# A wait for each chunk's gathers on GpSimd's queue, in the three attention passes of a graph network stack

## The chip, the cores and the metric

One core of one Trainium2 chip runs the whole program in one launch. The metric is the device time of that core in microseconds (us); lower is better. Engines are called TensorE (PE), VectorE (DVE), ScalarE (ACT), GpSimd (POOL) and SyncE (SP).

## The reference

The program is a stack of four graph layers, each followed by a feed-forward layer, over 6250 nodes with 256 features and 100000 edges sorted by destination. Three of its steps are graph attention: the first graph layer of its kind has 8 heads, the last layer has two of them with 4 heads. Each computes, for every edge, a weight from its source and destination, and sums the weighted rows of the sources into the destination:

```python
e = alpha_s[src] + alpha_d[dst]
e = jnp.where(e > 0, e, NEG_SLOPE * e)
emax = jax.ops.segment_max(e, dst, n)
w = jnp.exp(e - emax[dst])
wsum = jax.ops.segment_sum(w, dst, n)
att = w / wsum[dst]
out = jax.ops.segment_sum(att[:, :, None] * h[src], dst, n)
```

Two other graph steps sum source rows with no attention: one over 256 features, one over 64.

## The kernel before, in words

`gather_pass` does one such edge step. It is called five times, with these prefixes in the names of its tiles: `g` for the three attention passes (8, 4 and 4 heads, so H is 8 or 4), `g2p` (256 features, H = 0) and `gcnp` (64 features, H = 0). Between them lie phases of other work, each closed by a barrier of all engines (line 46).

The edges are cut into 56 chunks of 1792 (NC = 56): 128 partitions by J = 14 edges. GpSimd fetches the source rows of a chunk with 14 indirect DMAs, one for each j, each of 128 rows (line 717). They go into one of R = 4 slots of the tile `rows`, and all 14 add 16 to the semaphore `got[s]` of that slot. GpSimd's program is written out straight, with no loop. Before it fills a slot again it waits on `used`, which TensorE raises twice a chunk when its sums over the slot's rows are done (line 992): that is the only wait in GpSimd's loop, and it lets GpSimd run up to four chunks ahead.

The other engines work chunk by chunk. VectorE waits on `got[s]` in `start()` ahead of line 755 (`left`), a turn earlier than the rows are weighted; then come scans over the edges, forward (757, 762) and backward (769, 774), with four small transposes on TensorE between them (line 949), the exponents' arguments (778 to 791), and the multiplication of the rows by their weights in two halves (line 798). ScalarE makes the exponentials (907 to 910) and the one-hot matrices `hot` (882, 886) with which TensorE sums the rows into a window of 128 destinations (992), copies the window out (916) and prepares the shift matrix (894). TensorE shifts the window to its tiles (954) and VectorE adds it into `agg` (805). In a pass without heads TensorE is the engine that waits on `got[s]`.

SyncE loads `inj` and `reset` in blocks of 2 chunks (8 heads) or 4 chunks (4 heads), each time when `used` says that a block is done.

Waits of the other phases that the prediction uses: line 545, 1364 and 2193 are GpSimd's indirect DMAs that scatter rows after VectorE's lines 590, 1571 and 2264; line 2694 is a gather that follows GpSimd's own line 2690.

Of the kernel before, what the change touches and what calls it, by code (L numbers as in the profile page):

```python
# [20 lines left out]
J = 14  # L21
# [328 lines left out]
R = 4  # L350
# [273 lines left out]
def gather_pass(nc, g, name, table, width, heads=0, inject=None, begun=False):  # L624

    H = heads
# [5 lines left out]
    with Phase(nc, name) as ph:  # L632
# [14 lines left out]
        got = [ph.sem(f"got{s}") for s in range(R)]  # L647
# [43 lines left out]
        with nc.Block() as block:  # L691
            @block.sync
            def _(sp):
                def load(b, s):
                    chunks = bass.ds(b * B, B)
                    sp.dma_start(inj[:, s, :, :, :].rearrange("p c j q -> p (c j q)"),
                                 inject.rearrange("(p e) q -> p (e q)", p=P)[:, bass.ds(b * (B * J * Q), B * J * Q)]).then_inc(side[s], 16)
                    sp.dma_start(reset[:, s, :, :, :].rearrange("q c a p -> q (c a p)"),
                                 g.resets_dram[chunks, :, :].rearrange("(o c) a p -> o (c a p)", o=1).to_broadcast([Q, B * 2 * P])).then_inc(side[s], 16)
                if H:  # L700
                    for s in range(2):
                        load(s, s)
                    with sp.Fori(0, NC // (2 * B) - 1) as i:
                        for s in range(2):
                            sp.wait_ge(used, 2 * (2 * B * i + B * s + B - 1) + 4)
                            load(2 * i + 2 + s, s)

            @block.gpsimd
            def _(gp):
                nc.gpsimd.iota(base_i[:, :], [[P, NT + 1]], base=0, channel_multiplier=0).then_inc(seq, 1)  # L710
                for c in range(NC):
                    s = c % R
                    if c >= R:
                        gp.wait_ge(used, 2 * (c - R) + 4)
                    for j in range(J):
                        at = c * J + j
                        gp.indirect_dma_start(rows[:, s, j, 0:width + H], None, table, bass.IndirectOffsetOnAxis(g.src_idx[:, at:at + 1], 0)).then_inc(got[s], 16)  # L717

            @block.vector
            def _(dv):  # L720
# [924 lines left out]
def l3_gnn(nc, g, p):  # L1645
    gcn_table(nc, g, "gcn", p["W_gcn"])
    gather_pass(nc, g, "gcnp", g.table64, 64)
    turned_norm(nc, g, "n0", "gcn", p["b_gcn"], p["g0"], p["beta0"], heads=4, w=p["W1"], table_of=(p["a_src1"], p["a_dst1"]), table=g.table4, inject=g.inject4)
    gather_pass(nc, g, "g2", g.table4, D, 4, g.inject4)
    turned_norm(nc, g, "n1", "gat", p["b1"], p["g1"], p["beta1"], elu=True, heads=4, own_table=g.table4,  # L1650
                w=p["W2"], table_of=(p["a_src2"], p["a_dst2"]), table=g.table4, inject=g.inject4)
    gather_pass(nc, g, "g3", g.table4, D, 4, g.inject4)
    turned_norm(nc, g, "n2", "gat", p["b2"], p["g2"], p["beta2"], elu=True, heads=4, own_table=g.table4)
# [1450 lines left out]
```

## Time and profile before

| what | us |
|---|---|
| three timed runs: median (lowest to highest) | 8527.77 (8526.87 to 8529.27) |
| the profiled execution's own time | 8529.27 |
| its span, first to last instruction | 8527.5 |
| GpSimd busy in the three attention passes, of line 717 | 2238.3 |
| idle just before these instructions | 717.6 |
| VectorE's line 755 waiting for the gathers, in 147 of 168 chunks | 365.3 |

The profiled execution is the slowest of the three timed runs; 1.8 us of its time lie outside its span. An engine's busy time leaves out waits and the issue of instructions, so the 717.6 us of idle time belong to line 717 as much as the 2238.3 us do.

### The profile page before, as it was taken

The page shows a single profiled execution, that of the slowest core. Times are in us where ns is not written, and L with a number is a line of the kernel's source. Part 1 is how long each engine was busy: PE and PEld are TensorE (multiplying, and loading weights), DVE is VectorE, ACT ScalarE, POOL GpSimd, SP SyncE. Part 2 cuts the span into 40 slices and gives each one's busy share as a digit, 9 for nine tenths or more (in the row PEclk, how much of TensorE's full clock was granted, in tenths as well). Part 3 has the DMA queues.
Part 4 walks back from the last instruction along what each step waited for, and adds up shares of the span by engine and source line. Part 5 has one row for each costly group of instructions (what it writes and reads, how often), then busy time and mean ns, then how long its engine had stood idle before and what let it go on. Part 6 is the DMA issues. An engine that isn't in the chain of part 4 may idle for free. (4 is left out here: it accounts for less than half of the span.)

```text
span 8527.5 us, 99058 instructions
## 1 busy us (share of the span) xinstructions
PE 5287.1 (62%) x21044; PEld 3982.8 (47%) x21045; DVE 3825.3 (45%) x9108; ACT 3279.2 (38%) x7862; POOL 4613.8 (54%) x4841
## 2 busy tenths in 40 slices
PE   3269935777744555568954443556777577777596
PEld 2156634554433444445643333335555455556464
DVE  5643385777770000054540000256666566666354
ACT  0042303444434333334533333234443344445353
POOL 5021105777736777632217777677776677773421
PEclk9569956777776777769965555567777777776698
DMA  2144412444423333332221111134443344442323
GB/s 59 74 158 175 161 35 79 117 116 116 116 58 112 104 104 104 91 101 68 63 81 27 26 26 26 46 105 110 110 110 95 92 111 111 111 111 73 117 63 128
DMA packets 414772, 786.94 MB, mean 92 GB/s; under 512 B 117865, under 2 KB 267467, under 8 KB 407667
## 3 DMA queue, kind: packets, MB, share of 16 engines
q0 software_dynamic: 208304, 507.09, 21.6%
q1 hardware_dynamic: 196486, 236.49, 8.8%
q10 hardware_dynamic: 9532, 39.01, 1.1%
q14 instruction: 369, 3.02, 0.1%
q8 instruction: 81, 1.33, 0.1%
HBM read 600.84 MB, written 187.29 MB: 92 GB/s over the span
## 5 line engine op out<-in xcount | busy, mean ns | idle before, releaser
L717 POOL DMA_INDIRECT g_rows<-table,src_idx x2352 | 2238.3, 952 | 717.6 <-issue 717.0
L992 PE MATMUL g_p_win<-g_rows,g_hot 128*128 128x264 f32 (+1 forms) x4704 | 1523.3, 482 | 44.4 <-issue 41.3
L992 PEld LDWEIGHTS g_p_win<-g_rows,g_hot 128*128 128x128 f32 x4704 | 1083.7, 242 | 310.7 <-issue 92.2
L882 ACT ACTIVATE g_hot<-iota,near 128x128 f32<-128x128 f32 x2352 | 720.6, 386 | 436.3 <-PE g_p_win L992 389.3
L717 POOL DMA_INDIRECT g2p_rows<-rows,src_idx x784 | 751.4, 958 | 239.0 <-issue 239.0
L717 POOL DMA_INDIRECT gcnp_rows<-table,src_idx x784 | 750.4, 957 | 239.3 <-issue 239.3
L798 DVE TENSOR_TENSOR g_rows<-g_rows,g_p_w 128x1792 f32<-128x1792 f32 x336 | 679.1, 2021 | 27.0 <-ACT g_rows L910 2.7
L2337 POOL DMA_INDIRECT back<-e_y,e_idx x210 | 205.8, 980 | 706.4 <-DVE e_idx L2428 542.0
L949 PE MATMUL g_p_turn<-slide,g_a 128*8 128x128 f32 (+1 forms) x168 | 60.9, 362 | 730.8 <-DVE g_a L757 730.8
L901 ACT ACTIVATE g_resets_f<-fwd_reset 128x112 f32 (+3 forms) x168 | 54.9, 327 | 1177.9 <-DVE g_b L769 1066.0
L805 DVE TENSOR_TENSOR agg<-agg,g2p_p_out 128x256 f32 x112 | 42.1, 418 | 960.7 <-PE g2p_p_out L954 960.7
L805 DVE TENSOR_TENSOR agg<-agg,gcnp_p_out 128x64 f32 x112 | 20.4, 221 | 976.2 <-PE gcnp_p_out L954 975.9
L992 PE MATMUL g2p_p_win<-g2p_rows,g2p_hot 128*128 128x256 f32 x1568 | 424.0, 437 | 54.1 <-DMA g2p_rows<-rows,src_idx 54.1
L954 PE MATMUL gcnp_p_out<-gcnp_win,gcnp_moved 128*128 128x64 f32 x224 | 62.0, 433 | 583.2 <-DMA gcnp_rows<-table,src_idx 582.8
L992 PEld LDWEIGHTS g2p_p_win<-g2p_rows,g2p_hot 128*128 128x128 f32 x1568 | 360.2, 230 | 124.1 <-issue 54.5
L2360 PE MATMUL e_p_h<-agg,e_xt 128*128 x840 | 399.0, 598 | 0.0
L2374 PE MATMUL e_p_y<-e_w2s,e_ht 128*128 x1680 | 397.6, 379 | 0.7 <-DVE e_ht L2417 0.7
L954 PE MATMUL g2p_p_out<-g2p_win,g2p_moved 128*128 128x256 f32 x224 | 114.8, 667 | 455.1 <-DMA g2p_rows<-rows,src_idx 454.6
L949 PEld LDWEIGHTS g_p_turn<-slide,g_a 128*8 128x8 f32 (+1 forms) x168 | 14.8, 88 | 742.1 <-issue 742.1
L992 PE MATMUL gcnp_p_win<-gcnp_rows,gcnp_hot 128*128 128x64 f32 x1568 | 346.2, 421 | 22.9 <-DMA gcnp_rows<-table,src_idx 22.9
L886 ACT ACTIVATE g_hot<-g_hot,ones 128x896 f32<-128x896 f32 x336 | 350.0, 1042 | 10.9
L992 PEld LDWEIGHTS gcnp_p_win<-gcnp_rows,gcnp_hot 128*128 128x128 f32 x1568 | 341.2, 333 | 23.0 <-issue 23.0
(737 smaller groups left out, 11016.7 us busy)
## 6 DMA issues: line engine op xcount, KB each, us to landing
g_rows<-table,src_idx POOLq DMA_INDIRECT x2352
expert_rows<-e_zero SPq DMA_DIRECT2D x28, 1332.5 KB
c_row<-back SPq DMA_DIRECT2D x35, 896.0 KB, 7.5
e_xin<-expert_rows SPq DMA_DIRECT2D x210, 130.0 KB, 2.1
expert_rows<-e_zero SPq DMA_DIRECT2D x13, 970.0 KB
back<-agg ACTq DMA_DIRECT2D x7, 1792.0 KB, 34.2
g_inj<-inject SPq DMA_DIRECT2D x56, 224.0 KB
g2p_rows<-rows,src_idx POOLq DMA_INDIRECT x784
```

The costliest lines, as they stand in the source:

```text
L717: gp.indirect_dma_start(rows[:, s, j, 0:width + H], None, table, bass.IndirectOffsetOnAxis(g.src_idx[:, at:at + 1], 0)).then_inc(got[s], 16)
L798: V.tensor_tensor(x, x, weight[:, js, :].unsqueeze(3).to_broadcast([P, HALF, H, C]), ALU.mult).then_inc(weighed, 1)
L805: V.tensor_tensor(into, into, p_out[k][:, 0:W], ALU.add).then_inc(added, 1)
L882: last = nc.scalar.activation(hot[:, j, :], g.iota[:, :], ACT.Square, scale=-1.0, bias=g.near[:, bass.ds(c * J + j, 1)])
L886: nc.scalar.activation(ones, ones, ACT.Relu, scale=-1.0, bias=g.ones[:, 0:1]).then_inc(halves, 1)
L901: nc.scalar.activation(out[:, :, :], t[:, bass.ds(c * J, J)].unsqueeze(1).to_broadcast([P, q, J]), ACT.Identity).then_inc(spread, 1)
L949: nc.tensor.transpose(out, src, g.ident[0:rows_in, 0:rows_in]).then_inc(turned, 1)
L954: last = nc.tensor.matmul(p_out[k][:, 0:W], moved[:, s % 2, k * P:(k + 1) * P], win[:, :], start=True, stop=True)
L992: last = nc.tensor.matmul(p_win[:, 0:W], hot[:, j, :], rows[:, s, j, :], start=(j == 0), stop=(j == J - 1))
L2337: gp.indirect_dma_start(g.back, bass.IndirectOffsetOnAxis(idx[:, s:s + 1], 0), y[:, s, :], None, bounds_check=BACK - 1, oob_is_err=False). ...
L2360: last = nc.tensor.matmul(p_h[s % 2][:, :], xt[:, s % 2, k, :], w1s[:, of(at), k * F:(k + 1) * F].rearrange("p a f -> p (a f)"), start=(k ...
L2374: last = nc.tensor.matmul(p_y[s % 2][:, :], ht[:, s % 2, b, :], w2s[:, of(at), b * D:(b + 1) * D].rearrange("p a f -> p (a f)"), start=(b ...
```

## The change

After the 14 indirect DMAs of a chunk, GpSimd waits until all of that chunk's rows have landed, in the passes that have heads (H = 8 and 4). The two passes without heads are as before.

```diff
--- before.py
+++ after.py
@@ -715,6 +715,8 @@
                     for j in range(J):
                         at = c * J + j
                         gp.indirect_dma_start(rows[:, s, j, 0:width + H], None, table, bass.IndirectOffsetOnAxis(g.src_idx[:, at:at + 1], 0)).then_inc(got[s], 16)
+                    if H:
+                        gp.wait_ge(got[s], 16 * J * (c // R + 1))
 
             @block.vector
             def _(dv):
```

## Rows read from the trace of the kernel before

**Rows 1.** Costliest groups, of the page: busy us, mean ns | idle before, and its releaser.

```profile
L717 POOL DMA_INDIRECT g_rows<-table,src_idx x2352 | 2238.3, 952 | 717.6 <-issue 717.0
```

**Rows 2.** Waits of the whole span: us in total, times, longest us.

```profile
POOL g_rows L717 <- issue: 717.0, 2350, 0.6
...
POOL g_rows L717 <- PE g_p_win L992: 0.6, 2, 0.3
```

**Rows 3.** Line 717 over the whole span: duration ns min/median/max, first and last start.

```profile
L717 POOL DMA_INDIRECT g_rows<-table,src_idx x2352: 942/949/992, 1410.2 to 7710.9; - x196
...
L717 POOL DMA_INDIRECT gcnp_rows<-table,src_idx x784: 952/958/987, 4454.5 to 5442.7; - x196
```

**Rows 4.** Stretches inside the three passes: length, busy us (count) by engine, clock, DMA, GB/s.

```profile
1450.00:2390.00 940.00, 679.88 (x2255) 475.03 (x2256) 677.10 (x1502) 446.33 (x1230) 711.17 (x751) 0.74 0.43 116
5600.00:6540.00 940.00, 657.91 (x2236) 472.69 (x2235) 579.64 (x1490) 425.73 (x1225) 713.29 (x745) 0.73 0.41 110
6780.00:7710.00 930.00, 657.52 (x2233) 471.77 (x2232) 579.25 (x1485) 424.51 (x1224) 703.79 (x743) 0.74 0.41 111
```

**Rows 5.** Timeline of POOL, first pass, first gather, end of chunk 1, last gather: start, us.

```profile
1410.17 0.99 POOL L717 DMA_INDIRECT g_rows<-table,src_idx  x1 [0.59 <-issue]
...
1442.82 0.95 POOL L717 DMA_INDIRECT g_rows<-table,src_idx  x1 [0.30 <-issue]
1444.07 0.95 POOL L717 DMA_INDIRECT g_rows<-table,src_idx  x1 [0.30 <-issue]
1445.33 0.95 POOL L717 DMA_INDIRECT g_rows<-table,src_idx  x1 [0.30 <-issue]
...
1479.19 0.95 POOL L717 DMA_INDIRECT g_rows<-table,src_idx  x1 [0.30 <-issue]
...
2391.42 0.95 POOL L717 DMA_INDIRECT g_rows<-table,src_idx  x1 [0.30 <-issue]
```

**Rows 6.** Timeline of DVE, line 755 of chunks 1, 3 and 55, first pass.

```profile
1446.98 0.35 DVE L755 TENSOR_TENSOR g_p_v<-g_rows,g_p_v 128x112 f32<-128x112 f32 x1 [6.66 <-DMA g_rows<-table,src_idx]
...
1482.57 0.35 DVE L755 TENSOR_TENSOR g_p_v<-g_rows,g_p_v 128x112 f32<-128x112 f32 x1 [1.43 <-DMA g_rows<-table,src_idx]
...
2394.38 0.35 DVE L755 TENSOR_TENSOR g_p_v<-g_rows,g_p_v 128x112 f32<-128x112 f32 x1 [1.52 <-DMA g_rows<-table,src_idx]
```

**Rows 7.** Timelines of POOL and DVE, chunk 55 of the second pass and of the third.

```profile
6543.70 0.96 POOL L717 DMA_INDIRECT g_rows<-table,src_idx  x1 [0.30 <-issue]
...
6546.64 0.26 DVE L755 TENSOR_TENSOR g_p_v<-g_rows,g_p_v 128x56 f32<-128x56 f32 x1 [3.65 <-DMA g_rows<-table,src_idx]
...
7710.88 0.95 POOL L717 DMA_INDIRECT g_rows<-table,src_idx  x1 [0.30 <-issue]
...
7713.83 0.26 DVE L755 TENSOR_TENSOR g_p_v<-g_rows,g_p_v 128x56 f32<-128x56 f32 x1 [3.56 <-DMA g_rows<-table,src_idx]
```

**Rows 8.** Timelines: GpSimd's indirect DMAs right after a wait, and what they wait for.

```profile
663.20 0.45 DVE L2264 COPY_PREDICATED e_y<-e_bad,e_fill 128x256 f32<-128x256 int32 x1
664.50 1.02 POOL L2193 DMA_INDIRECT back<-e_y,e_idx  x1 [34.47 <-DVE e_y L2264]
...
1334.66 0.45 DVE L590 COPY t_row<-t_out 128x280 f32<-128x280 f32 x1 [4.34 <-PE t_out L476]
1335.97 1.01 POOL L545 DMA_INDIRECT inject<-t_row,t_idx  x1 [14.70 <-DVE t_row L590]
...
5483.53 0.44 DVE L1571 COPY agg<-n_out 128x268 f32<-128x268 f32 x1 [2.33 <-PE n_out L1436]
5484.84 1.01 POOL L1364 DMA_INDIRECT inject<-agg,first_edge  x1 [29.38 <-DVE agg L1571]
```

**Rows 9.** Timelines of DVE and ACT: a plain instruction right after a wait, first pass.

```profile
1452.32 0.39 DVE L769 TENSOR_TENSOR_SCAN g_b<-g_resets_b,g_p_v 128x112 f32<-128x112 f32 x1
...
1452.74 0.39 ACT L901 ACTIVATE g_resets_f<-fwd_reset 128x224 f32<-128x224 bf16 x1 [9.97 <-DVE g_b L769]
```

**Rows 10.** Line 2193 and its transfers, issue to landing, us.

```profile
L2193 POOL DMA_INDIRECT back<-e_y,e_idx x64: 969/978/1178, 664.5 to 1083.8; - x64
...
DMA to landing us min/median/max: 2.1/2.4/6.3
```

## The prediction

> **What bounds the kernel now.** I read the costliest groups first, because the change touches one line. There line 717 of the attention passes is the largest group of the whole program: 2352 indirect DMAs (3 passes, 56 chunks, 14 each), 2238.3 us busy and 717.6 us idle before them [rows 1]. The reader is to see that these add up to 2955.9 us, or 1.257 us for each gather, and that the idle time is laid to "issue", which means that no other engine held them up. The waits say it again: 717.0 us in 2350 of the 2352 cases are issue, and the wait that the loop does have, for TensorE's sums, is seen twice with 0.6 us in total [rows 2]. So inside a pass GpSimd never stops: it takes its 1.25 us for a gather, 14 of these for a chunk, and is never refused a slot.
>
> Then I asked whether that steady beat is what the passes wait for. The timeline has the first gather of the first pass at 1410.17 and the last at 2391.42 [rows 5], 783 intervals in 981.25 us, which is 1.253 us each and 17.54 us for a chunk. The other engines follow it: VectorE's line 755, the first that touches the rows, sat idle 1.43 to 6.66 us for the gathers in three chunks of that pass [rows 6] and over 3.5 us at the end of the other two [rows 7]. In the stretches by engine no other engine is full: TensorE is busy 680 of 940 us, VectorE 677 in the pass with 8 heads and 580 in those with 4, while GpSimd is at 711 and, with its 0.30 us of issue per gather (751 x 0.30 = 225 us), at 936 of 940 [rows 4]. Whatever is added between two gathers of GpSimd adds to the pass.
>
> **The change part by part.** It removes nothing and moves nothing. It adds one wait on GpSimd after each chunk's 14 gathers, 168 in all. Queued behind it on GpSimd is only the wait for a free slot, long satisfied, and the 14 gathers of the next chunk; for these waits VectorE (line 755), and behind it all the rest. No other queue is moved past. The last wait of each pass has no gather behind it: the other engines work on for some 15 us or more and the barrier waits for them, so it is hidden by them and costs 0. That leaves 3 x 55 = 165 waits.
>
> Each turns the gap between the last gather of a chunk and the first of the next into three parts.
>
> First, the landing: from the end of the 14th gather's instruction to the moment when all rows are there. VectorE waits for the same semaphore value today, so its line 755 shows it. Chunk 1: 1446.98 - (1444.07 + 0.95) = 1.96 us. Chunk 55 of the first pass: 2394.38 - 2392.37 = 2.01 [rows 5, 6]. Chunk 55 of the second pass 6546.64 - 6544.66 = 1.98, of the third 7713.83 - 7711.83 = 2.00 [rows 7]. Chunk 3 of the first pass is the long one of these with 1482.57 - 1480.14 = 2.43 [rows 5, 6]. I take 1.96, the shortest of these, since the transfers then share the DMA engines with less.
>
> Second, the restart: how long after its release GpSimd's first indirect DMA begins. In the stream this is not seen, as the next one is prepared while one runs. Where GpSimd waits for VectorE, it is: 664.50 - 663.65 = 0.85, 1335.97 - 1335.11 = 0.86, 5484.84 - 5483.97 = 0.87 us after the end of VectorE's instruction [rows 8]. ScalarE, released in the same way, begins 1452.74 - 1452.71 = 0.03 us after it [rows 9]. So GpSimd begins 0.86 - 0.03 = 0.83 us later than ScalarE would at one release; for VectorE, whose own start after a landing no row shows, I take 0.80 us.
>
> Third, what falls away: the 0.30 us of issue that stands before every gather now [rows 5].
>
> The sum for a wait is 1.96 + 0.80 - 0.30 = 2.46 us, and a chunk takes 17.54 + 2.46 = 20.0 us in place of 17.54. Then 165 x 2.46 = 406 us. I found nothing that gives any of it back: the other engines get more slack, which they don't need, and at the end of every pass VectorE stands waiting for the gathers already, so the work after the last gather is as long as before. Against the profiled execution's own 8529.3 us this is 8935; it is the highest of the three runs, 1.5 us over their median, so I say 8933 us against the median 8527.8.
>
> A page of the Trainium skill would have the landing shorter. Each scatter of line 2193 lands 2.4 us (median) after its issue [rows 10], of which the instruction itself is 0.98, so 1.4 us after its end, where line 755 shows 1.96 for the gathers. The Trainium skill ("DMA: Bandwidth & Descriptors", Anatomy of one DMA) puts a DMA of GpSimd at about 2.0 us plus its bytes over 436 GB/s; for 128 rows of 264 words that is an estimate of 2.3 us from issue, 1.36 after the end, near the scatter's row. By it the wait would cost 1.36 + 0.86 - 0.30 = 1.92 us and the change 317 us, 8845 in all. The sum above keeps to line 755.
>
> **The rivals.**
>
> *A shorter landing or restart, slower by 260 to 340 us.* The scatters of line 2193 are the nearest rows of one indirect DMA followed to its landing. With their 2.4 us: 2.4 - 0.98 + 0.86 - 0.30 = 1.98 us for a wait, 327 us, 8855. If instead the restart is hidden (the engine prepares its next gather while it waits), the cost is 1.96 - 0.05 = about 1.9 us, 315 us, 8843. Against the first speaks that VectorE is released only after 1.96 us today, against the second that no wait of GpSimd before an indirect DMA in rows 8 shows it.
>
> *A longer landing, slower by over 460 us.* Chunk 3 has 2.43 us. If every chunk were like it, a wait would cost 2.43 + 0.87 + 0.04 - 0.30 = 3.04 us (0.04 for a first gather of 0.99 us in place of 0.95 [rows 5]) and the change 502 us, 9030; if only the 55 of the first pass, with its wider and more frequent side loads: 55 x 3.04 + 110 x 2.50 = 442 us, 8970. For it speaks that the wait now exposes every delay of every landing; against it that 4 of the 5 lie within 0.05 us.
>
> *No change.* The wait would be hidden if GpSimd had room, that is if its next gather were held back by a slot (`used`) for over 2.5 us anyway. The waits show 0.6 us in all [rows 2]. So 8528, and hardly to be believed. That the wait finds its value reached at once, and so does nothing, would give the same; it stands directly behind the last issue, and the landing takes 1.96 us.
>
> *Faster.* The beat of 1.25 us might be back-pressure of the DMA queue rather than GpSimd's own work. Then 14 gathers that start on an emptied queue would go faster, and it decides from 2.46 / 14 = 0.18 us for each on: with 1.05 us a gather a chunk would take 14 x 1.05 + 2.46 = 17.2 us and the program 168 x 0.34 = 57 us less, 8471. Against it: the gathers of the pass with 64 features move a quarter of the bytes and take 958 ns against 949 [rows 3], the shortest of all 2352 is 942 ns, the first gathers of a pass, on an empty queue, are no faster (0.99), and the DMA engines are busy to 0.43 at most [rows 4].
>
> **How the numbers follow.** The forecast (slower by 340 to 460 us) has 0.84, the shorter landing or restart 0.08, the longer 0.04, no change 0.02, faster 0.02. The predicted time is the forecast's, 8933. The range takes the bounds of the two unknown prices: below the hidden restart and the scatters' landing, 8843, above the long landing in the first pass, 8970; I round these to 8844 and 8972. Times of this kernel agree within 0.03%, and about 0.2% (17 us) is what a measurement of it tells from no change. So slower 0.96, same 0.02, faster 0.02.
>
> **What would show it.** In the changed kernel line 717 of `g_rows` should keep its count and its 2238 us of busy time within some 10 us, while the idle time before it rises from 717.6 to about 1120 us, the new part laid to the DMA `g_rows<-table,src_idx` in 165 to 168 cases. Each first gather of a chunk should start about 2.8 us after the end of the last, and about 0.8 us after VectorE's line 755. The first gather of the first pass to its last should take 981 + 55 x 2.46 = 1117 us. TensorE, VectorE and ScalarE should keep their busy times and be idle longer, and the two passes without heads should be as long as before. I am wrong if gathers after the wait are shorter than 0.94 us, if the idle time grows by less than 300 us, or if the passes grow by less than GpSimd's idle time does, which would mean that they were not GpSimd's.

## The result and the profile after

The change made the kernel slower: 8829.1 us median (8825.4 to 8830.3, four runs) against 8527.8 us, a ratio of 1.0351 with a 95% interval of 1.0338 to 1.0364. The forecast was slower, by 405 us; it came out slower by 301 us. The direction and the place are those of the forecast, but the size is a quarter smaller than the forecast and the time lies below the range, whose lower end was 8844 us.

First the costliest groups of the page of the changed kernel (busy us, mean ns | idle before, releaser), to be set beside [rows 1]:

```profile
span 8819.6 us, 99217 instructions
...
L717 POOL DMA_INDIRECT g_rows<-table,src_idx x2352 | 2231.6, 949 | 1016.1 <-issue 667.1
```

The gathers themselves are as before (2231.6 us busy against 2238.3). The idle time before them rose from 717.6 to 1016.1 us. Both together grew by 3247.7 - 2955.9 = 291.8 us, and the span by 8819.6 - 8527.5 = 292.1 us: everything that the change cost is in this one group. The profiled execution of the changed kernel took 8821.4 us, somewhat less than its timed runs, so the traces speak of 292 us where the medians speak of 301.

The waits (us in total, times, longest), beside [rows 2]:

```profile
POOL g_rows L717 <- issue: 667.1, 2187, 0.6
...
DVE g_p_v L757 <- DMA g_rows<-table,src_idx: 656.9, 163, 10.2
...
POOL g_rows L717 <- DMA g_rows<-table,src_idx: 349.0, 165, 2.7
```

GpSimd has 165 waits for the gathers, as counted in the prediction, with 349.0 us, or 2.115 us each, where 0.305 us of issue stood (the issue time fell by 50 us, 165 x 0.305). VectorE's line 757 (755 before) now stands idle 656.9 us for the gathers in place of 365.3. It had the slack and didn't need it.

The timelines of POOL and DVE in the changed kernel, at the end of chunks 0, 1 and 2 of the first pass (start, us), beside [rows 5, 6]:

```profile
1410.53 0.99 POOL L717 DMA_INDIRECT g_rows<-table,src_idx  x1 [0.59 <-issue]
...
1426.85 0.95 POOL L717 DMA_INDIRECT g_rows<-table,src_idx  x1 [0.30 <-issue]
1429.77 0.35 DVE L757 TENSOR_TENSOR g_p_v<-g_rows,g_p_v 128x112 f32<-128x112 f32 x1 [3.09 <-DMA g_rows<-table,src_idx]
1429.93 0.94 POOL L717 DMA_INDIRECT g_rows<-table,src_idx  x1 [2.14 <-DMA g_rows<-table,src_idx]
...
1446.18 0.95 POOL L717 DMA_INDIRECT g_rows<-table,src_idx  x1 [0.30 <-issue]
1449.03 0.35 DVE L757 TENSOR_TENSOR g_p_v<-g_rows,g_p_v 128x112 f32<-128x112 f32 x1 [8.26 <-DMA g_rows<-table,src_idx]
1449.19 0.95 POOL L717 DMA_INDIRECT g_rows<-table,src_idx  x1 [2.06 <-DMA g_rows<-table,src_idx]
...
1465.45 0.94 POOL L717 DMA_INDIRECT g_rows<-table,src_idx  x1 [0.30 <-issue]
1468.33 0.35 DVE L757 TENSOR_TENSOR g_p_v<-g_rows,g_p_v 128x112 f32<-128x112 f32 x1 [4.26 <-DMA g_rows<-table,src_idx]
1468.49 0.94 POOL L717 DMA_INDIRECT g_rows<-table,src_idx  x1 [2.10 <-DMA g_rows<-table,src_idx]
...
2488.91 0.94 POOL L717 DMA_INDIRECT g_rows<-table,src_idx  x1 [0.30 <-issue]
```

Two things are to be read here. VectorE begins 1.97, 1.90 and 1.94 us after the end of the last gather (1429.77 - 1427.80 for the first), so the landing is what it was. And GpSimd's next gather begins 0.16 us after VectorE, three times out of three, where the prediction had 0.80 us. Over all 165 waits the middle value of this last time is 0.17 us, and that of VectorE's start after the 14th gather's end is 1.91 us (1.93 us in the kernel before). From the first gather of the pass to its last it is 1078.38 us in place of 981.25; 97.1 us by 55 is 1.77 us for a chunk in this pass.

The stretches inside the three passes (columns as in [rows 4]) show the other engines' work unchanged and thinner:

```profile
1450.00:2480.00 1030.00, 679.57 (x2236) 473.76 (x2237) 675.03 (x1495) 443.53 (x1222) 706.11 (x748) 0.72 0.39 106
5700.00:6740.00 1040.00, 662.95 (x2238) 475.65 (x2238) 581.97 (x1491) 428.27 (x1232) 713.18 (x747) 0.71 0.37 100
6960.00:8000.00 1040.00, 664.72 (x2264) 476.62 (x2264) 588.79 (x1510) 429.12 (x1237) 711.89 (x755) 0.72 0.37 100
```

GpSimd is busy 706 us of 1030 in the first pass, where it was 711 of 940.

So the question was why the restart costs 0.16 us here and 0.86 us in [rows 8]. Another view of the trace of before offers a reason. Line 1364 and lines 2192 and 2193 have entries of GpSimd's sequencer (POOLq) beside the scatter's own. The sequencer is the part of the engine that takes its instructions in order and waits on semaphores. Durations in ns, first and last start:

```profile
L2192 POOLq EVENT_SEMAPHORE  x64: 17/17/33632, 630.1 to 1083.0; - x64
L2193 POOLq MOVE  x64: 29/29/41, 663.7 to 1083.1; - x64
```
```profile
L1364 POOLq MOVE  x98: 29/29/29, 5484.0 to 6713.0; - x98
L1364 POOL DMA_INDIRECT inject<-agg,first_edge x98: 980/983/1695, 5484.8 to 6722.0; - x98
```

In both, a register instruction stands in front of the DMA and starts at once when VectorE is done (663.65, then 663.7; 5483.97, then 5484.0). The DMA follows 0.8 us later. At line 1364 the wait is on this MOVE; at 2193, as at 545, it is on a no-op of its own one line above (`gp.nop(nofuse=True)`, the EVENT_SEMAPHORE, one of which lasted 33.6 us). In the changed kernel nothing stands between the release and the gather: the wait for the landing is on the gather itself, and the older wait for `used`, now an instruction of its own (line 714), has long been passed. That gave two theories. **Theory A:** a DMA that carries its own wait is prepared before the release; one behind another instruction is prepared only after it. **Theory B:** a DMA's landing releases GpSimd faster than an engine does.

### The profile page after: what moved, and what is told of

Same layout as the page of the kernel before. It is cut to its first block and busy times, and to the rows that moved or that the text cites. A ratio compares the mean times of both kernels' runs of the same rounds, so it can differ in the third digit from the quotient of the medians.

```text
span 8819.6 us, 99217 instructions
## 1 busy us (share of the span) xinstructions
PE 5294.8 (60%) x21044; PEld 3990.4 (45%) x21045; DVE 3823.4 (43%) x9108; ACT 3278.3 (37%) x7862; POOL 4601.6 (52%) x4841
## 5 line engine op out<-in xcount | busy, mean ns | idle before, releaser
L717 POOL DMA_INDIRECT g_rows<-table,src_idx x2352 | 2231.6, 949 | 1016.1 <-issue 667.1
```

## The experiments

All change only lines of `gather_pass`; the rest is as before. GpSimd's wait between two chunks ("the gap") is the number that tells them apart. The kernel before, run again beside each experiment, took 8531.8 us beside the first, the third and those with 13 and 12 gathers waited for, and 8520.5 us beside the others.

**One instruction behind the wait.**

```diff
                     if H:
                         gp.wait_ge(got[s], 16 * J * (c // R + 1))
+                        nc.gpsimd.sem_inc(passed, 1)
```

> The changed kernel with one more instruction on GpSimd behind each of its 168 new waits, an increment of a semaphore that nobody reads, so that the wait no longer sits on the gather itself. Theory A (a gather that carries its own wait has been prepared before the release and begins some 0.2 us after it; a gather behind another instruction is prepared only after the release): the gap between two chunks grows from 2.11 us in the changed kernel to about 2.75 us, which is what the prediction had; 165 x 0.64 = 106 us more than the changed kernel, ratio to before about 1.048. Theory B (the short restart comes from the kind of releaser, a DMA instead of another engine): the gap stays at 2.1 to 2.2 us and the ratio at 1.035.

(`passed` is a semaphore of the pass that no engine waits on.) Measured: 8947.2 us, ratio 1.0488 (1.0470 to 1.0505). The costliest group, the wait, and the timelines of POOL and DVE at the end of chunk 0:

```profile
L718 POOL DMA_INDIRECT g_rows<-table,src_idx x2352 | 2237.7, 951 | 1135.9 <-issue 701.0
```
```profile
POOL g_rows L718 <- DMA g_rows<-table,src_idx: 434.9, 164, 3.4
```
```profile
1425.71 0.95 POOL L718 DMA_INDIRECT g_rows<-table,src_idx  x1 [0.30 <-issue]
1428.61 0.35 DVE L759 TENSOR_TENSOR g_p_v<-g_rows,g_p_v 128x112 f32<-128x112 f32 x1 [3.10 <-DMA g_rows<-table,src_idx]
1429.31 0.95 POOL L718 DMA_INDIRECT g_rows<-table,src_idx  x1 [2.66 <-DMA g_rows<-table,src_idx]
```

A wait is now 434.9 / 164 = 2.65 us, and the gather begins 0.70 us after VectorE (1429.31 - 1428.61) in place of 0.16. One cheap instruction (17 ns in the trace) lengthens the gap by 0.54 us each time, as theory A has it and theory B has not. A gap of 2.65 us is near the 2.76 us of the prediction (1.96 + 0.80). The total of 8947 us is near the forecast of 8933 in part by luck, because the instruction also brings something that nobody foretold. In every sixth chunk (8, 14, up to 50, in each pass) the second gather comes late:

```profile
1568.42 0.94 POOL L718 DMA_INDIRECT g_rows<-table,src_idx  x1 [2.65 <-DMA g_rows<-table,src_idx]
1570.96 0.95 POOL L718 DMA_INDIRECT g_rows<-table,src_idx  x1 [1.60 <-issue]
```

These 24 pauses of 1.6 us in place of 0.3 are 31 us, or a quarter of what this kernel costs over the changed one. They are there in all three kernels with an instruction behind the wait, at the same chunks, and in none in which the wait is on the gather or in which there is no wait. Their cause is open.

**The same instruction with no wait**, added to the kernel before.

```diff
                         gp.indirect_dma_start(...).then_inc(got[s], 16)
+                    if H:
+                        nc.gpsimd.sem_inc(passed, 1)
```

> The kernel before, with no added wait, but with an increment of an unread semaphore by GpSimd after each chunk's gathers in the three passes. Theory A says that an instruction between two gathers costs only when it has to wait, since otherwise the next gather is prepared while the last one runs: gaps stay at 0.30 us, ratio 1.000 (within 0.002). The rival (the 0.54 us that the same instruction cost behind the wait are its own price): 165 x 0.54 = 89 us, ratio 1.010.

Measured: 8518.4 against 8520.5 us, ratio 0.9998 (0.9989 to 1.0008), and the group is that of before:

```profile
L718 POOL DMA_INDIRECT g_rows<-table,src_idx x2352 | 2231.9, 949 | 717.3 <-issue 716.6
```

So the 0.54 us are not the instruction's own price. They appear only where it has been held by the wait, and so do the pauses.

**Another releaser.** GpSimd waits for VectorE's first instruction on the rows in place of the landing.

```diff
-                        gp.wait_ge(got[s], 16 * J * (c // R + 1))
+                        gp.wait_ge(att, len(ATT) * c + 2)
```

> The wait for the landing is replaced by a wait for VectorE's first instruction on the chunk's rows (attention step 'left'), which itself waits for the landing; it sits on the gather itself, and the releaser is an engine. Theory A: the gap between two chunks is VectorE's 1.91 us after the last gather, plus the instruction's 0.35 us (8 heads) or 0.26 us (4 heads), plus 0.15 to 0.2 us: 2.44 and 2.35 us; (2.14 + 2.05 + 2.05) x 55 = 343 us over before, ratio 1.040. Theory B: after an engine's release the gather begins 0.85 us later: 3.1 and 3.0 us, 2.75 x 165 = 454 us over before, ratio 1.053.

Measured: 8892.2 us, ratio 1.0423 (1.0406 to 1.0441). GpSimd's wait, and a chunk's end in the timelines of the second pass:

```profile
POOL g_rows L717 <- DVE g_p_v L757: 413.9, 165, 3.5
```
```profile
5750.22 0.96 POOL L717 DMA_INDIRECT g_rows<-table,src_idx  x1 [0.30 <-issue]
5753.12 0.26 DVE L757 TENSOR_TENSOR g_p_v<-g_rows,g_p_v 128x56 f32<-128x56 f32 x1 [5.75 <-DMA g_rows<-table,src_idx]
5753.65 0.95 POOL L717 DMA_INDIRECT g_rows<-table,src_idx  x1 [2.48 <-DVE g_p_v L757]
```

The gather begins 5753.65 - 5753.38 = 0.27 us after the end of VectorE's instruction, and not 0.85 us. It is 0.27 us at every one of the 165 waits. Theory B is out: an engine's release is about as quick as a landing's. The gap of 413.9 / 165 = 2.51 us is a little over the 2.38 us expected: 0.27 us stands where 0.15 to 0.2 was taken, and in some chunks VectorE came late (longest wait 3.5 us).

**Both together**, as the scatters of [rows 8] have them: wait for VectorE, and the increment behind it.

> GpSimd waits for VectorE's first instruction on the rows, and an increment of an unread semaphore stands behind the wait: both things that the scatters have from which the restart was taken. Theory A: in the passes with 4 heads the next gather begins 0.27 us (release by VectorE, wait on the gather) plus 0.54 us after the end of VectorE's instruction, 0.81 us, near the 0.86 us of those scatters; gap 1.92 + 0.26 + 0.81 = 3.0 us. If the two don't add, it stays between 0.3 and 0.6 us after it.

Measured in one run: 8992.7 us. The end of a chunk in the timelines of the second pass:

```profile
5727.22 0.96 POOL L718 DMA_INDIRECT g_rows<-table,src_idx  x1 [0.30 <-issue]
5730.13 0.26 DVE L759 TENSOR_TENSOR g_p_v<-g_rows,g_p_v 128x56 f32<-128x56 f32 x1 [3.74 <-DMA g_rows<-table,src_idx]
5731.18 0.95 POOL L718 DMA_INDIRECT g_rows<-table,src_idx  x1 [3.00 <-DVE g_carry L762]
```

Here it is 5731.18 - 5730.39 = 0.79 us after the end of VectorE's instruction: the two parts add to nearly the 0.85 to 0.87 us of [rows 8]. The middle value of all 165 is the same 0.79 us. (The trace names line 762 as the releaser; it is only the last VectorE instruction before the gather. The wait is on line 759's.)

**The scatters' own form.** A bounds check on each gather of all five passes.

```diff
-... bass.IndirectOffsetOnAxis(g.src_idx[:, at:at + 1], 0)).then_inc(got[s], 16)
+... bass.IndirectOffsetOnAxis(g.src_idx[:, at:at + 1], 0), bounds_check=NP - 1, oob_is_err=False).then_inc(got[s], 16)
```

> The changed kernel, with a bounds check on every gather of all five passes, as the scatters have it from which the restart was taken; a register instruction of its own then stands before each gather and takes the wait. Theory A: the gap between two chunks is 1.91 + 0.16 + 0.54 = 2.6 us or a little more, as with the semaphore increment, while within a chunk the gaps stay at 0.30 us. Theory B (kind of releaser): 2.1 us.

Measured in one run: 9143.2 us. First what the trace has of line 717 (durations in ns, then what GpSimd sat idle for: us, times), then the end of chunk 0 in the timelines:

```profile
L717 POOLq MOVE  x3920: 29/29/38, 1410.1 to 8314.5; - x196
L717 POOL DMA_INDIRECT g_rows<-table,src_idx x2352: 992/998/1049, 1410.9 to 8325.1; - x196
...
  DMA g_rows<-table,src_idx: 427.5, 163
```
```profile
1427.91 1.00 POOL L717 DMA_INDIRECT g_rows<-table,src_idx  x1 [0.30 <-issue]
1430.87 0.35 DVE L757 TENSOR_TENSOR g_p_v<-g_rows,g_p_v 128x112 f32<-128x112 f32 x1 [3.88 <-DMA g_rows<-table,src_idx]
1431.56 0.99 POOL L717 DMA_INDIRECT g_rows<-table,src_idx  x1 [2.65 <-DMA g_rows<-table,src_idx]
```

The same register instruction as with the scatters now stands before each gather (3920 times), and the waits are 427.5 / 163 = 2.62 us, as theory A has it. These instructions also record when the sequencer goes on to the next gather. Here they are at the end of chunk 0, in the stretches from 1430 to 1431 and from 1431 to 1432 us:

```profile
L717 POOLq MOVE  x1: 29/29/29, 1430.8 to 1430.8; - x1
L717 POOLq MOVE  x2: 29/29/29, 1431.3 to 1431.9; - x2
```

The MOVE that was held starts at 1430.8, that of the next gather at 1431.3, and the released gather itself only at 1431.56. So the sequencer is taken up by one gather for 0.5 us (0.52 us is the commonest distance of two MOVEs) before the engine begins it. That is the size of the 0.54 us, and where nothing holds the sequencer it happens while an earlier gather runs.

The run also shows a price that was not foretold: each gather is 50 ns longer (998 ns against the 949 of [rows 3]), and since all five passes live by GpSimd's beat, this gives an estimated 3920 x 0.05 = 196 us more.

**What is waited for.** The wait covers only the first 13, or the first 12, of a chunk's 14 gathers; the rest add to a semaphore `late[s]` of their own, for which VectorE waits as well. The diff is that for 13.

```diff
+        late = [ph.sem(f"late{s}") for s in range(R)]
+        OUT_ = 1 if H else 0
...
-                        gp.indirect_dma_start(...).then_inc(got[s], 16)
+                        gp.indirect_dma_start(...).then_inc(late[s] if j >= J - OUT_ else got[s], 16)
                     if H:
-                        gp.wait_ge(got[s], 16 * J * (c // R + 1))
+                        gp.wait_ge(got[s], 16 * (J - OUT_) * (c // R + 1))
...
-                        dv.wait_ge(got[s], c_uses(c, s, 16 * J))
+                        dv.wait_ge(got[s], c_uses(c, s, 16 * (J - OUT_)))
+                        dv.wait_ge(late[s], c_uses(c, s, 16 * OUT_))
```

> The wait is for 13 of the chunk's 14 gathers; the 14th has a semaphore of its own, for which VectorE alone waits. If the price is the time from the end of the gather waited for to its landing, less what GpSimd does meanwhile: the 13th has ended 1.25 us before the 14th, so 1.91 - 1.25 = 0.66 us are left, plus some 0.2 us of restart, a gap of 0.86 us in place of 0.30: 165 x 0.56 = 92 us over before, ratio 1.011. If the price is one of stopping as such (a fixed restart), the cost stays over 200 us.

> The wait is for 12 of the chunk's 14 gathers. The 12th has ended 2.51 us before the 14th, more than the 1.91 us of its landing, so the wait finds its value reached: gap 0.30 us, same as before, ratio 1.000 (within 0.002). If a wait costs something even when it is satisfied (the rival), 165 x its price shows here.

Measured: with 13 waited for 8655.7 us, ratio 1.0144 (1.0127 to 1.0160); with 12, 8537.7 us, ratio 1.0006 (0.9997 to 1.0016). Waits with 13:

```profile
POOL g_rows L719 <- DMA g_rows<-table,src_idx: 176.1, 165, 2.7
```

The costliest group with 12:

```profile
L719 POOL DMA_INDIRECT g_rows<-table,src_idx x2352 | 2238.1, 952 | 721.5 <-issue 715.3
```

A wait whose value is reached costs nothing: 721.5 us idle against 717.6, and the difference is in 8 waits that did have to wait, 6.2 us in all. With one gather left out, the cost falls to less than half of the changed kernel's. It is 176.1 / 165 = 1.07 us a gap where 0.86 was expected. The longest wait is 2.7 us, as long as in the changed kernel, though one gather less is waited for, so some landings take over a microsecond longer than the rest; those late ones weigh more where the usual wait is short. The trace of before has such chunks too: there the mean time from the 14th gather's end to VectorE's start is 2.14 us, beside a middle value of 1.93, and in the changed kernel 1.95 beside 1.91. What delays them was not tried.

**Twice the waits**, after the 7th gather too (`HALF` is 7).

```diff
+                        if H and j % HALF == HALF - 1:
+                            gp.wait_ge(got[s], 16 * (J * (c // R) + j + 1))
-                    if H:
-                        gp.wait_ge(got[s], 16 * J * (c // R + 1))
```

> The changed kernel with a second wait in each chunk: GpSimd waits for the landing after the 7th gather as well as after the 14th, both waits on the gather that follows. That is 168 waits in the middle and 165 between chunks. If each wait has a price of its own, 2.11 us of gap in place of 0.30: 333 x 1.81 = 603 us over before, ratio 1.071, and 349.0 us of GpSimd's waits for the gathers become about 703 us. If part of the price was per chunk or per pass (the rival), it is less, down to a ratio of 1.035 to 1.05.

Measured: 9117.9 us, ratio 1.0703 (1.0685 to 1.0721), 597 us over the 8520.5 of before. The costliest group and GpSimd's waits:

```profile
L717 POOL DMA_INDIRECT g_rows<-table,src_idx x2352 | 2231.1, 949 | 1314.7 <-DMA g_rows<-table,src_idx 660.8
```
```profile
POOL g_rows L717 <- DMA g_rows<-table,src_idx: 660.8, 315, 2.4
POOL g_rows L717 <- issue: 616.0, 2019, 0.6
POOL g_rows L717 <- PE g_p_win L994: 37.9, 18, 2.4
```

315 + 18 = 333 waits with 698.7 us are 2.10 us each. (18 are laid to TensorE, whose semaphore guards the slot; their length is that of a landing.) The price is one for each wait, without loss or discount.

## Why the prediction missed

**What bounds the kernel: right.** All of the cost went through to the end: 291.8 us in line 717's group and 292.1 us in the span, and twice the waits cost twice as much. The tail after the last gather of a pass is unchanged: nothing was absorbed or added there.

**How many waits: right.** 165, as the trace counts them.

**First term, the landing: right.** 1.96 us was said; 1.90 to 1.97 us were found after chunks 0 to 2. Over all chunks the middle value is 1.91 us, where the same count of the kernel before gives 1.93.

**Third term, the 0.30 us that fall away: right.** Issue time fell by 50 us in 165 gaps.

**Second term, the restart: the step that failed.** The prediction took 0.80 us from [rows 8]. It is 0.16 us after VectorE's start. With this a wait costs 1.94 + 0.16 - 0.30 = 1.80 us, and 165 of them 297 us, beside the 292 of the profiled execution and the 301 of the medians. The rows were read rightly, but they were of another form: at lines 545, 1364 and 2193 the wait is on an instruction in front of the DMA, a no-op or a register instruction. The kernel's text shows the no-ops and the bounds checks, and the entries of GpSimd's sequencer show the rest; neither was used. The runs show the difference one by one: a gather that carries its wait 0.16 us, the same gather behind one 17 ns instruction 0.70 us, the same with the scatters' register instruction 0.69 us (1431.56 - 1430.87), and with no wait none at all. The cause that fits all of these is preparation ahead of the release, and the MOVEs of the run with the bounds check show about 0.5 us of the sequencer's time for each gather, before the gather begins. What the sequencer does in that time is not shown. By the prediction's own sign it was wrong too: the idle time grew by 298.5 us, and it had said that less than 300 would refute it.

**The range.** The rival with the short restart was on the list, "315 us, 8843", and it is what happened; it got 0.08, together with a shorter landing, because [rows 8] seemed to exclude it. Its bound was 1.9 us for a wait, on the assumption that landing and VectorE's start are 0.05 us apart; the runs gave 1.77 to 1.83 us.

The estimate from the Trainium skill ("DMA: Bandwidth & Descriptors", Anatomy of one DMA), 8845 us, is nearer to 8829 than the forecast, but by two errors that nearly cancel: its landing of 1.36 us after the end of the instruction is not seen (1.9 us here), and it was put together with the same wrong restart. The same section says that waits are held at the issuing sequencer before the DMA is dispatched. The trace agrees: through the 2.1 us GpSimd's queue stands still, as does everything behind it.

**The other rivals.** A faster beat on an emptied queue did not show: the median gather is 946 ns after the change and 949 before. A landing that lengthens did not show either.

## What to carry to other kernels

Before a restart is priced from other waits in a trace, look at what carries the wait there: the DMA itself, or an instruction in front of it (a no-op, a register move for a bounds check, a semaphore increment). On an engine that bounds its pass, a wait for its own last DMA costs the landing plus the restart each time, 1.8 us here after the 0.3 us of issue that fall away, while a wait that leaves out its last two DMAs costs nothing: if GpSimd must be held to its landings, let the wait leave out the last gathers. And a bounds check that is not needed on 3920 gathers is worth dropping by itself.

## What the runs showed that was not expected

- An instruction of 17 ns between a wait and an indirect DMA costs 0.54 us at each release, and 0.00 us where it is not held (ratio 0.9998).
- With an instruction behind the wait, the second gather of every sixth chunk starts 1.3 us late. The cause is open.
- VectorE's completion releases GpSimd's gather after 0.27 us.
- A bounds check makes each indirect gather of 128 rows 50 ns longer (998 against 949 ns).
- A wait for all but the last gather still shows single waits of 2.7 us, beside a mean of 1.07 us.
